# Moving the transfers that repeat the first layer's outputs from SyncE's queue to ScalarE's

## The diff under test

The two transfers of each chunk are issued in ScalarE's program, behind the ReLU of t1, with a wait for the ReLUs of t2; they go to ScalarE's queue. SyncE's program has no wait for `o_high` any more. The number, size and semaphores of the transfers are the same.

```diff
@@ SyncE
-            def repeat_t2(n, k):
-                if k in REPEATED_AT_ONCE:
-                    return
-                sp.wait_ge(o_high, 3 * (n * NCH + k) + 2)
-                for rows, at, m in t2_halves(k):
-                    other = slice(P - rows.stop, P - rows.start)
-                    cols = slice(at * P, (at + m) * P)
-                    sp.dma_start(t2_high[k % 2][other, cols], t2_high[k % 2][rows, cols]).then_inc(t2_twice[k % 2], 16)
...
             for n in range(IMAGES):
                 for k in range(NCH):
-                    repeat_t2(n, k)
                     if n + 1 < IMAGES:
...
@@ ScalarE, relu(n, k)
                 act.wait_ge(c_done, 2 * (n * NCH + k) + 2)
                 nc.scalar.activation(t1_high[k % 2][:, 0:m * P], t1_bank[:, 0:m * P], ACT.Relu).then_inc(o_high, 1)
+                if k not in REPEATED_AT_ONCE:
+                    act.wait_ge(o_high, 3 * (n * NCH + k) + 2)
+                    for rows, at, h in t2_halves(k):
+                        other, cols = slice(P - rows.stop, P - rows.start), slice(at * P, (at + h) * P)
+                        act.dma_start(t2_high[k % 2][other, cols], t2_high[k % 2][rows, cols]).then_inc(t2_twice[k % 2], 16)
```

## The program it belongs to

```python
xs = jnp.fft.rfft2(x, axes=(1, 2)).reshape(B, H, 65, 8, 96)
o1r = relu(einsum(xr, w1[0]) - einsum(xi, w1[1]) + b1[0])
o1i = relu(einsum(xi, w1[0]) + einsum(xr, w1[1]) + b1[1])
o2r = einsum(o1r, w2[0]) - einsum(o1i, w2[1]) + b2[0]
o2i = einsum(o1i, w2[0]) + einsum(o1r, w2[1]) + b2[1]
z = softshrink(o2r, 0.01) + 1j * softshrink(o2i, 0.01)
out = jnp.fft.irfft2(z.reshape(B, H, 65, 768), s=(128, 128), axes=(1, 2)) + x
```

## Baseline

| | us |
|---|---|
| median of 3 runs | 640.09 (639.26 to 640.29) |
| the profiled execution's own time | 641.88 |
| its span, slowest core | 640.0 (cores 634.0 to 640.0) |
| PE busy | 586.2 (92%) |
| DVE busy | 521.7 (82%) |
| ACT busy | 444.3 (69%) |
| POOL busy | 377.6 (59%) |
| chain that ended last, by engine | PE 64%, DVE 14%, POOL 10%, ACT 4%, issue 3%, DMA 3% |

### Profiler output for the unedited kernel

One profiled execution on the slowest core, in us unless ns is written; L12 is line 12 of the kernel. 1 busy time (PEld: TensorE's weight loads), 2 busy tenths in 40 slices (PEclk: granted clock), 3 DMA queues, 4 the chain that ended last, 5 costly groups with the idle time before them and its releaser, 6 DMA issues.

```text
span 640.0 us, 16499 instructions; the slowest of 8 cores (634.0 to 640.0 us)
## 1 busy us (share of the span) xinstructions
PE 586.2 (92%) x6480; PEld 503.0 (79%) x6480; DVE 521.7 (82%) x1117; ACT 444.3 (69%) x817; POOL 377.6 (59%) x462
## 2 busy tenths in 40 slices
PE   5959999989997999997997999998999799999695
PEld 5957888869996788877996778886998687776694
DVE  1735888879977799988996879997996879998796
ACT  4634778767756588877775678886775656666684
POOL 3067556622578866640569966661358886664298
PEclk9987999999997999999999999999999899999898
DMA  8942740000746661120673584022373710000054
GB/s 236 253 130 75 195 122 15 14 9 34 226 138 218 217 213 48 32 66 31 196 232 124 188 240 140 14 63 58 93 235 102 231 47 14 13 15 13 18 198 181
DMA packets 43062, 75.07 MB, mean 117 GB/s; under 512 B 7429, under 2 KB 15338, under 8 KB 42986
## 3 DMA queue, kind: packets, MB, share of 16 engines
q1 hardware_dynamic: 42976, 74.03, 38.0%
q10 hardware_dynamic: 10, 0.00, 0.0%
HBM read 44.98 MB, written 25.17 MB: 110 GB/s over the span
## 4 chain that ended last, share of the span: by engine, by line
PE 64%; DVE 14%; POOL 10%; ACT 4%; issue 3%; DMA 3%; SPq 0%; POOLq 0%; ACTq 0%; DVEq 0%
PE banks L609 13%; PE banks L572 12%; PE banks L509 9%; PE banks L565 7%; PE banks L535 4%; PE banks L539 3%; PE banks L541 3%; PE banks L540 3%; PE banks L626 2%; PE banks L628 2%; PE banks L627 2%; DVE banks L969 2%; DVE t_rest L999 2%; DVE zt L980 1%; PE banks L640 1%
## 5 line engine op out<-in xcount | busy, mean ns | idle before, releaser
L427 POOL TENSOR_TENSOR rest<-xs,high 96x512 f16<-96x512 f32 (+2 forms) x136 | 148.8, 1115 | 5.3 <-ACT high L728 0.4
L422 POOL CAST high<-xs 96x1024 f16<-96x1024 f32 x60 | 62.1, 1035 | 96.2 <-PE banks L572 96.2
L461 POOL TENSOR_TENSOR ring<-ring,above 128x252 f32<-128x252 f32 x72 | 48.6, 675 | 101.7 <-DVE ring L1009 101.2
L969 DVE SCALAR_TENSOR_TENSOR banks<-banks,scaled,above 128x768 f32<-128x768 f32 (+1 forms) x60 | 60.7, 1012 | 23.5 <-ACT above L753 23.5
L626 PE MATMUL banks<-gh_high,zt 128*128 128x128 f16 x384 | 73.1, 226 | 5.6 <-DVE zt L992 5.6
L509 PE MATMUL banks<-fx_scaled,xt 128*128 128x128 f32 x576 | 75.0, 276 | 0.0
L609 PE MATMUL banks<-w_t_high,t_high 128*128 128x192 f16 x260 | 64.5, 248 | 11.1 <-DVE t_rest L959 8.9
L627 PE MATMUL banks<-gh_rest,zt 128*128 128x128 f16 x384 | 73.0, 226 | 0.0
L628 PE MATMUL banks<-gh_low,zt 128*128 128x128 f16 x384 | 72.8, 225 | 0.0
L509 PEld LDWEIGHTS banks<-fx_scaled,xt 128*128 128x128 f32 x576 | 69.3, 192 | 0.6
L539 PE MATMUL banks<-fh_high,yt 128*128 128x128 f16 x384 | 67.4, 220 | 2.5 <-DVE xs L946 1.4
(11 more groups left out here) (164 smaller groups left out, 1882.6 us busy)
## 6 DMA issues: line engine op xcount, KB each, us to landing
xt<-x SPq DMA_DIRECT2D x48, 512.0 KB, 5.5
ring<-x SPq DMA_DIRECT2D x72, 256.0 KB, 3.9
out<-ring SPq DMA_DIRECT2D x72, 256.0 KB, 2.9
out<-xt SPq DMA_DIRECT2D x24, 256.0 KB, 2.0
t_high<-t_high SPq DMA_DIRECT2D x116, 32.0 KB, 1.9
zt<-w SPq DMA_DIRECT2D x1, 192.0 KB
zt<-w SPq DMA_DIRECT2D x1, 144.0 KB
mir<-mirror SPq DMA_DIRECT2D x1, 128.0 KB, 15.6
```

What stands on the lines that cost most here:

```text
L427: last = nc.gpsimd.tensor_tensor(rest[k % 2][:, part, 0:m * P], xs[k % 2][:, part, 0:m, :].rearrange("c k m -> c (k m)"), high[k % 2][0:C, ...
L969: nc.vector.scalar_tensor_tensor(d, d, lam[n % 2], above[:, 0:m, :], ALU.add, ALU.min).then_inc(z_ready, 1)
```

## Measured

Slower: a run takes 6.0% more time than it did.

| | before | after |
|---|---|---|
| median, us | 639.75 (4 runs) | 699.53 (4 runs, 676.72 to 730.09) |
| ratio after / before | | 1.0601, 95% interval 1.0558 to 1.0643 |
| the profiled execution's own time, us | 641.88 | 679.66 |
| its span, slowest core, us | 640.0 | 677.6 (cores 659.1 to 677.6) |
| granted clock, cores | 0.970 to 0.979 | 0.948 to 0.974 |

The ratio leaves out two of the four executions after, in which TensorE of a whole die was granted a lower clock; the median does not, so the ratio is the number to go by: 639.75 x 0.0601 = 38 us lost, where 24 were forecast.

A forecast was written before the change was run, and what follows sets the result against it. TensorE was nearly always busy with ScalarE close behind; after the change ScalarE would set the round in chunks with a magnitude sum. 640 + 24 us of added issue time gave 664 us, range 649 to 675 us.

The forecast's parts named there:

- The repeats cost nothing where they are, so nothing is to be won: In each image's 17 chunks: SyncE has no other work, and TensorE waited for a repeat once in 120, for 0.8 us.
- The repeats are issued about 0.5 us later, behind t1's ReLU: In ScalarE's program: t1's ReLU stands ahead of the repeat, moving its issue from 228.38 to 228.92.
- Two issues of 0.557 us each go into ScalarE's program, whose 0.44 us of idle time cannot hold them, and the round becomes 5.84 us: Chunks with a magnitude sum: 1.11 us of issue added, 0.44 us idle; the 5.17 us round grows 0.67 us, set by ScalarE.
- 36 chunks with a sum, 0.67 us each, make 24 us: Twelve chunks with a magnitude sum in each of three images, each round 0.67 us longer: 24 us in all.
- In the chunks without a sum the issues go into idle time: ScalarE idles 1.06 us before the threshold and 0.44 us before the copy there; 1.11 us fits, nothing counted.
- Loads issued at once will make some repeats late; nothing is added for that, since ScalarE is late itself there: An image's first chunks: SyncE issues all twelve next-image loads at once; late repeats add nothing beyond rounding in the likeliest case.

## Looking back

### Why the prediction was wrong

The change made the kernel slower by 6.0% (ratio 1.0601, interval 1.0558 to 1.0643), about 38 us; 24 us were forecast, with a range that ended at 35. The main cause is two losses of like size: 18 to 23 us from repeats that land late beside the next image's loads, so that TensorE stands and then runs at a lower clock, and 14 to 16 us from issue time on a ScalarE that was already full. The direction and the second of these were forecast; the step that failed is the one that put nothing down for the first.

- **The repeats cost nothing where they are, so nothing is to be won.** Right. TensorE had waited for a repeat once in 120, for 0.8 us, and no kernel with repeats on ScalarE's queue was faster than the one before. The reason given, that SyncE has no other work in these chunks, was not right: it issues the next image's loads there.
- **The repeats are issued about 0.5 us later, behind t1's ReLU.** Not so in the full chunks: the first issue starts with that ReLU (257.23), 0.03 us behind the end of t2's ReLUs. In the first chunks of an image it is 0.6 us, since t1's ReLU waits for TensorE there.
- **Two issues of 0.557 us each go into ScalarE's program, whose 0.44 us of idle time cannot hold them, and the round becomes 5.84 us.** Right in the main: both together took 1.12 us, and the round of a chunk with a magnitude sum went from 5.17 to 5.77 us. That it came out so near is partly luck. The work behind the issues started only 0.75 us later and not 1.11, as the first issue ran beside the ReLU; and ScalarE was not busy all the round, as forecast, but stood 0.60 us for VectorE's threshold, which had waited for ScalarE. The two errors nearly cancel. With one of the two issues given back to SyncE, ahead of its loads, the rounds were 5.17 us again and the ratio 1.0019 (0.9991 to 1.0047). With the magnitude sums cut to 64 elements while both issues stayed, and the loads held behind the repeats, the rounds were 5.18 us, and the time fell by 14 us (663.9 to 649.6).
- **36 chunks with a sum, 0.67 us each, make 24 us.** Too much. The rounds of the first image took 5.58 us before, not 5.17, so ScalarE had more room there and they lost only 0.19 us; the row used came from the second image. By the rounds of the slowest core this term is 16 us.
- **In the chunks without a sum the issues go into idle time.** Right: the usual rounds of the last image, which has no sums, are 5.17 us before and after.
- **Loads issued at once will make some repeats late; nothing is added for that, since ScalarE is late itself there.** This is the step that failed, and so did its reason: in the first of these chunks ScalarE stood 6.59 us waiting for TensorE. SyncE's wait for t2's ReLUs looked like part of the repeat, and was also what spaced the loads; and in SyncE's queue the repeats stood ahead of the chunk's loads. With both gone the twelve loads leave in 9.84 us, the repeats of the first chunks take 6.5 us to land instead of 2.4, and TensorE, which needs them 4 to 5 us after their issue (one round), stands for 2.8 us twice in the second image and for 5.0 us in the third, until the second repeat of the chunk has landed. Behind such a pause its granted clock is 0.50, at the 1.2 GHz level, for 3 to 6 us. Rounds of 11.7 and 12.9 us follow where 6.1 and 5.6 us had been, and smaller ones behind them: 17.6 us on the slowest core, nearly half of the whole loss. With only the repeats of each image's chunks 1 to 5 on ScalarE's queue and all loads issued at once, the kernel still lost 3.1%; with the full change but the loads held until each chunk's repeats had landed, the loss fell from 6.0% to 3.6%.

So the 38 us have two parts of like size. ScalarE's issue time in chunks in which it was already full is 14 us by the run with short sums and 16 by the rounds. Repeats that are late beside loads of another queue are 18 us by the rounds; by the runs they are 23: 15 us less were lost when the loads waited for the repeats, and some 8 us were left even with that wait and short sums (the longest round of these was traced to a late repeat, the others were not).

That pacing alone does not mend the second part was not expected either. With SyncE waiting for t2's ReLUs again, and the repeats on ScalarE's queue, the loss stayed at 4.8% (4.0 to 5.6%), and TensorE stood for 3.62 us for a repeat: in the first chunks a load had left 0.35 to 0.6 us before the repeats. A later issue is not the whole of it: with one repeat on each queue, two issued at the same 231.4 us landed after 4.6 us on ScalarE's queue and 2.6 us on SyncE's, ahead of the loads. How the rest splits between the moment of issue in the first chunks and the sharing of the DMA engines by two queues is not settled; a kernel with ScalarE's repeats ahead of t1's ReLU was not tried.

The Trainium skill, "DMA: Bandwidth & Descriptors", section "Issuing engines are not separate DMA queues", says that transfers started by the scalar, sync or gpsimd engine run on the same 16 DMA engines and interleave, and that starting them on several engines saves only sequencer time. The trace agrees: the repeats on a queue with nothing else in it took 6.5 us while the loads ran, and 1.7 to 1.9 us once they were through. The same section calls the time to start a transfer usually small beside the transfer; here it was 0.55 us against 1.9 us, and it was the issuing engine that had no room for it.

### What to carry to other kernels

Before a transfer is moved to another engine's queue, ask two things: how much idle time that engine has in the round in which it will issue, with 0.55 us put down for each issue of this size, since the busy share does not count it; and what else the old engine's wait was holding back. A small transfer that a matmul waits for within a few microseconds belongs ahead of the large ones in their own queue, where it took 2.4 us in the median. To hold the large ones back until it has landed took back 15 of the 38 us here and left some 8 us of late repeats. A median of landing times over the whole span says nothing on this; take it in the window in which the large loads run.

### What the runs showed of the hardware

- A transfer of 64 partitions x 512 B holds ScalarE's program for as long as SyncE's: 0.554 us in the median against 0.557. In a full chunk ScalarE did no other work meanwhile beyond the ReLU that started with the first issue: the sum began 0.12 us behind the end of the second issue.
- A repeat of 32 KB within SBUF took 1.9 us in the median once the loads were through, and 6.5 us beside loads of 512 KB on the other queue. With one repeat on each queue, the one ahead of the loads in their own queue landed in 1.7 to 2.4 us, the one on the other queue in 2.3 to 4.6 us (medians of the eight cores).
- A pause of 2.8 us of TensorE was followed by a granted clock of 0.50 in the next 4 us and 0.73 in the 4 us behind those, so the pause cost about 6 us in all (the round grew from 6.1 to 11.7). Shorter pauses had the same behind them: one of 2.03 us a clock of 0.57 in the 4 us that followed. The Trainium skill, "TensorE: Matmul & The Clock Gate", section "Part 1: The HAM clock gate (the "warmup" mystery)", has it that the engine's activity is what lifts it from 1.2 to 2.4 GHz; the trace agrees, as 0.50 stands right behind the pause and 1.00 comes back under steady matmuls.
